# Two attention fronts, the opening and the state-space tail of a two-layer decoder block, changed in one kernel

**Profile.** How to read it: one execution, slowest core, us unless ns; L and a number is a source line. 1 busy time by engine, 2 the same in 40 slices (tenths; PEclk the granted TensorE clock), 3 DMA queues, 4 the chain that set the end, 5 groups by cost and what they waited for, 6 DMA issues and landing times. The chain is left out here.

```text
span 2788.3 us, 34759 instructions
## 1 busy us (share of the span) xinstructions
PE 2408.3 (86%) x10287; PEld 892.3 (32%) x10344; DVE 2085.6 (75%) x3063; ACT 1536.6 (55%) x1850; POOL 297.7 (11%) x330
## 2 busy tenths in 40 slices
PE   5888755999999979999566579999999999997998
PEld 3555411222222224444223123333333333332443
DVE  5666678999997023344597789999999999977675
ACT  5544565776767953333343466666676766654111
POOL 4655600000000000000055000000000000000000
PEclk8988955999999989999688679999999999998998
DMA  4344498000000107766100522013113111111100
GB/s 116 129 137 136 136 154 93 25 25 25 25 23 27 31 26 190 192 192 181 25 0 5 124 65 58 27 42 92 29 30 89 43 29 29 29 35 36 80 1 8
DMA packets 186929, 190.79 MB, mean 68 GB/s; under 512 B 18496, under 2 KB 158981, under 8 KB 185473
## 3 DMA queue, kind: packets, MB, share of 16 engines
q1 hardware_dynamic: 186653, 188.97, 26.2%
q10 hardware_dynamic: 144, 0.10, 0.0%
HBM read 144.12 MB, written 41.42 MB: 67 GB/s over the span
## 5 line engine op out<-in xcount | busy, mean ns | idle before, releaser
L2520 DVE TENSOR_TENSOR y_acc<-y_acc,y_probs 128x1024 f32<-128x1024 f32 x408 | 496.5, 1217 | 34.0 <-ACT y_probs L2216 23.7
L2216 ACT ACTIVATE y_probs<-y_E,y_mask_bias 128x1024 f32<-128x1024 f32 x416 | 441.2, 1112 | 66.3 <-PE y_E L2301 47.1
L1164 ACT ACTIVATE x_probs<-x_E 128x1024 f32<-128x1024 f32 x408 | 396.8, 1021 | 137.0 <-PE x_E L1210 134.3
L1305 DVE TENSOR_REDUCE x_maxima<-x_M 128x1 f32<-128x496 f32 x676 | 420.5, 668 | 25.4 <-PE x_M L1192 14.0
L2310 PE MATMUL y_O<-y_probs,y_values 128*64 128x512 f32 x1664 | 402.3, 604 | 0.0
L2300 PE MATMUL y_E<-y_qa,y_ks 128*128 128x512 f16 x832 | 319.5, 384 | 1.2 <-ACT y_copied L2192 1.2
L2301 PE MATMUL y_E<-y_qb,y_ks 66*128 66x512 f16 x832 | 317.7, 382 | 0.0
L2192 ACT ACTIVATE y_copied<-y_M 128x1024 bf16<-128x1024 f32 x164 | 167.9, 1024 | 209.7 <-PE y_M L2267 209.7
L2458 DVE TENSOR_REDUCE y_maxima<-y_M 128x2 f32<-128x1024 f32 (+1 forms) x195 | 238.8, 1224 | 35.6 <-PE y_M L2267 23.4
L1629 DVE TENSOR_TENSOR f_hidden<-f_act_out,f_spread 128x512 f32<-128x512 f32 x160 | 110.7, 692 | 169.5 <-ACT f_act_out L1513 161.9
L1223 PE MATMUL x_O<-x_probs,x_values 128*32 128x512 f32 x1632 | 217.3, 605 | 0.9 <-ACT x_probs L1164 0.6
(11 more groups left out here) (471 smaller groups left out, 3179.4 us busy)
## 6 DMA issues: line engine op xcount, KB each, us to landing
f_spread<-comb_dram SPq DMA_DIRECT2D x160, 256.0 KB, 3.9
y_values<-v_dram SPq DMA_DIRECT2D x208, 128.0 KB, 2.2
v_dram<-a_v_out SPq DMA_DIRECT2D x26, 512.0 KB, 2.7
k_dram<-a_k_parts SPq DMA_DIRECT2D x26, 512.0 KB, 3.4
x_values<-v_dram SPq DMA_DIRECT2D x100, 128.0 KB, 2.1
f_weights<-f_w_in SPq DMA_DIRECT2D x80, 128.0 KB, 2.3
y_ks<-k_dram SPq DMA_DIRECT2D x75, 128.0 KB, 2.9
v_dram<-a_v_out SPq DMA_DIRECT2D x26, 256.0 KB, 2.0
```

The lines of the kernel that those rows point to most:

```text
L1164: nc.scalar.activation(probs[:, n % 2, 2 * g:2 * g + 2, :], psE[:, 2 * g:2 * g + 2, :], ACT.Exp).then_inc(exped, 1)
L1305: V.tensor_reduce(maxima[:, 2 * h + j, qt, c:c + 1], psM[(2 * entry + j) % 3][:, 0:CHUNK0], AX.X, ALU.max).then_inc(max_done, 1)
L2216: A(probs[:, i, :], psE[:, 2 * (i % 2):2 * (i % 2) + 2, :].rearrange("p a b -> p (a b)"), ACT.Exp, bias=mask_bias[:, bass.ds(c * TILES_IN_ ...
L2520: ins = V.tensor_tensor(acc[:, u % 2, :], acc[:, u % 2, :], probs[:, i, :], ALU.add)
```

**Starting point.**

| what | before |
|---|---|
| median of 3 runs (lowest to highest) | 2792.28 us (2788.86 to 2794.58) |
| the profiled execution's own time | 2790.04 us |
| its span in the profile | 2788.3 us |
| busy: PE, DVE, ACT, POOL | 86%, 75%, 55%, 11% |
| 400 to 460 us: PE, DVE, ACT busy of 60 us; granted clock | 33.91, 51.21, 44.88 us; 0.50 |
| 460 to 490 us: the same of 30 us; granted clock | 15.69, 24.73, 8.33 us; 0.61 |
| 700 to 800 us: the same of 100 us; granted clock | 93.41, 93.41, 70.09 us; 1.00 |
| 2000 to 2100 us: the same of 100 us; granted clock | 97.19, 96.68, 69.25 us; 1.00 |

**Task.**

```python
# layer 0
x = x + ttt_attention(layernorm(x))          # 4 heads, chunks of 256 tokens; fast weights updated after a chunk,
                                             # each update with 5 Newton-Schulz rounds and a renormalisation
x = x + cross_attention(layernorm(x), ctx)   # 8 heads of 16; softmax over 6404 keys
x = x + moe(layernorm(x))                    # 160 experts, top 8, inner size 64
# layer 1
x = x + selective_scan(layernorm(x))         # 256 channels, 16 states, causal conv, y * silu(z), out projection
x = x + cross_attention_null(layernorm(x), ctx, mask)   # 8 heads of 64, unit-length q and k, a null key: 6405 keys
x = x + moe(layernorm(x))                    # 8 experts, top 2 per linear
# in the first mixer
q, k = rms_norm(q) * w_q, rms_norm(k) * w_k  # over 128 features
q, k = l2_normalize(q), l2_normalize(k)      # per head of 32 features
```

**Modification.** Opening: the real-key row is spread over the partitions in two loads, the first a quarter of it; the null value moves to the later group of loads. The product with the norm weights comes before the RMS factor is known, and the RMS factor is applied to the small per-head tensor and not to the large one; three helpers of eight instructions become three instructions; square roots and sigmoids on a one-column tile are placed ahead of the real ones; more context pieces go into the fills before the first update (54 for 37) and fewer into the last ones (16 for 26). First cross attention: all near keys are loaded ahead of the queries, the far keys in 32 pieces between the value loads of the units; four copy buffers for two; the first 8 pairs of unit 1 go through ScalarE copies into a buffer of their own, which VectorE folds at tiles 2, 4, 6 and 8 of unit 0. State-space tail: gating and out-projection go by channel half and not by token half. Second cross attention: 51 key tiles for 52 and 272 key columns for 512 in the last turn of the maxima; three of four unit-length products on GpSimd; the query loads in another order, with the front's matmuls waiting for four of them; the product of wq and g_norm later in VectorE's program; one more turn unrolled at the end of a unit.

```diff
@@ -91,12 +91,12 @@
 K_ROWS = ((0, 0), (16, 0), (32, 1), (48, 2), (64, 0), (80, 0), (96, 1))
 M_ROW0 = 112
 FIRST_KEYS = 16 * P
-FILLS = (("stats", 4), ("xn", 2), ("proj0", 4), ("proj1", 4), ("sums", 4), ("ms", 4), ("qk", 4), ("hs", 3),
-         ("tr0", 4), ("tr1", 4))
+FILLS = (("stats", 4), ("xn", 3), ("proj0", 4), ("proj1", 4), ("sums", 6), ("ms", 8), ("qk", 6), ("hs", 6),
+         ("tr0", 6), ("tr1", 7))
 FILLS_GRADIENT = (("fwd", 2), ("hid", 3), ("dX", 3), ("gtot", 2), ("pow", 1), ("X", 1))
 FILLS_ROUND = (("A", 2), ("A2", 2), ("Xn", 2))
 FILLS_UPDATE = (("wtot", 3), ("root", 2), ("wT", 3))
-FILLS_END = (("last0", 4), ("last1", 4), ("q_stats", 4), ("q_norm", 4), ("q_tr", 5), ("q_split", 5))
+FILLS_END = (("last0", 2), ("last1", 2), ("q_stats", 3), ("q_norm", 3), ("q_tr", 3), ("q_split", 3))
 QS_ROWS = ((0, 0), (16, 1), (32, 0), (48, 0), (64, 2), (96, 1))
 QM_PARTS = (0, 1, 0)
...
@@ -266,18 +267,19 @@
                                  (wkv1[0:CTX, :], d.wkv1[0:CTX, :]), (wkv1[CTX:, :], d.wkv1[CTX:, :])):
                     sp.dma_start(dst, src).then_inc(load_c, 16)
                 sp.dma_start(real[CTX:CTX + 1, :], d.real_keys.unsqueeze(0)).then_inc(got_real, 16)
-                sp.dma_start(real[0:CTX, :], d.real_keys.partition_broadcast(CTX)).then_inc(spread_real, 16)
+                sp.dma_start(real[0:CTX, INVERT_AT[0]], d.real_keys[INVERT_AT[0]].partition_broadcast(CTX))\
+                    .then_inc(spread_real, 16)
                 for s in range(3):
                     sp.dma_start(ctx_in[s][0:CTX, :], d.ctxT[:, 256 * s:256 * s + 256]).then_inc(got_ctx[s], 16)
-                for dst, src in ((ident[:], d.ident), (k.mhalf[:], d.mhalf), (bk0[:], d.bk0),
-                                 (null_v[:], d.null_v)):
+                for dst, src in ((ident[:], d.ident), (k.mhalf[:], d.mhalf), (bk0[:], d.bk0)):
                     sp.dma_start(dst, src).then_inc(load_c, 16)
                 for dst, src in ((qkv_w[:], d.qkv_w), (fast[:], d.fast), (block_mask[:], d.block_mask),
-                                 (lr_b[:], d.lr_b.partition_broadcast(P)),
+                                 (lr_b[:], d.lr_b.partition_broadcast(P)), (null_v[:], d.null_v),
                                  (norm_w[:], d.qk_norm_w.partition_broadcast(P)), (fast_bd[:], d.fast_bd),
                                  (w1t_bd[:], d.w1t_bd), (wq0[:], d.x0_wq), (bq0[:], d.x0_bq),
                                  (bo0[:], d.x0_bo.partition_broadcast(P))):
                     sp.dma_start(dst, src).then_inc(load, 16)
+                sp.dma_start(real[0:CTX, REST], d.real_keys[REST].partition_broadcast(CTX)).then_inc(spread_rest, 16)
                 for rows in (k.qs[80:96, :, :, :], k.qs[112:P, :, :, :]):
                     sp.dma_start(rows.rearrange("p a b n -> p (a b n)"), d.x0_zeros).then_inc(zeroed, 16)
...
@@ -467,21 +469,22 @@
                     ACTIVATE(qkv[:, t, :], B[(t + 2) % 4][:, 0:396], ACT.Copy).then_inc(s_evac, 1)
                     if t in (3, 7):
                         fill("proj0" if t == 3 else "proj1")
-                e.wait_ge(to_sqrt, 1)
-                ACTIVATE(ninit[:], wn[:], ACT.Sqrt).then_inc(from_sqrt, 1)
                 e.wait_ge(s_evac, TILES)
                 ACTIVATE(sq[:], qkv[:, :, 0:256].rearrange("p t (a b) -> p t a b", a=2), ACT.Square).then_inc(s_sq, 1)
                 fill("sums")
                 e.wait_ge(s_abs, 1)
                 ACTIVATE(le[:], la[:], ACT.Exp).then_inc(s_exp, 1)
+                e.wait_ge(s_qk, 1)
+                e.wait_ge(to_pow, 2)
+                ACTIVATE(sq[:], qk[:], ACT.Square).then_inc(s_sq, 1)
                 fill("ms")
                 e.wait_ge(s_u, 1)
                 ACTIVATE(ll[:], lu[:], ACT.Ln).then_inc(s_ln, 1)
-                e.wait_ge(s_qk, 1)
-                ACTIVATE(sq[:], qk[:], ACT.Square).then_inc(s_sq, 1)
                 fill("qk")
                 e.wait_ge(to_sqrt, 2)
-                ACTIVATE(hn[:], hs[:], ACT.Sqrt).then_inc(from_sqrt, 1)
+                ACTIVATE(ninit[:], wn[:], ACT.Sqrt)
+                ACTIVATE(hn[:], hs[:], ACT.Sqrt).then_inc(from_sqrt, 2)
+                ACTIVATE(table[:], half[:, 0:1], ACT.Sigmoid)
                 fill("hs")
                 for j in range(6):
                     e.wait_ge(s_tr3, j + 1)
@@ -517,6 +520,8 @@
                         fill("A")
                         if r < 2:
                             query_gates(c, r)
+                        if r == 2:
+                            ACTIVATE(table[:], half[:, 0:1], ACT.Sqrt)
                         fill("A2")
                         e.wait_ge(s_Xp, n + 1)
                         ACTIVATE(X[:], B[1][:, 0:192].rearrange("p (a b) -> p a b", a=3), ACT.Copy).then_inc(s_Xs, 1)
@@ -809,46 +819,42 @@
                 e.wait_ge(s_sq, 1)
                 step(V.tensor_reduce(ms[:], sq[:].rearrange("p t a b -> p (t a) b"), AX.X, ALU.add))
                 V.tensor_scalar(ms[:], ms[:], 1.0 / D, 1e-6, ALU.mult, ALU.add).then_inc(to_pow, 1)
-                fill("ms")
-                e.wait_ge(from_pow, 2)
-                step(V.tensor_tensor(qk[:], qkv[:, :, 0:256].rearrange("p t (a b) -> p t a b", a=2),
-                                     rms[:].rearrange("p (t a) -> p t a", a=2).unsqueeze(3)
-                                     .to_broadcast([P, TILES, 2, P]), ALU.mult))
-                V.tensor_tensor(qk[:].rearrange("p t a b -> p t (a b)"), qk[:].rearrange("p t a b -> p t (a b)"),
-                                norm_w[:].unsqueeze(1).to_broadcast([P, TILES, 256]), ALU.mult)\
-                    .then_inc(s_qk, 1)
                 e.wait_ge(s_exp, 1)
                 V.tensor_scalar(lu[:], le[:], 1.0, None, ALU.add).then_inc(s_u, 1)
                 e.wait_ge(s_u, 1)
                 step(V.tensor_scalar(la[:], lu[:], -1.0, None, ALU.add))
                 step(V.tensor_tensor(le[:], le[:], la[:], ALU.subtract))
                 step(V.reciprocal(la[:], lu[:]))
+                fill("ms")
+                e.wait_ge(s_sq, 2)
+                V.tensor_reduce(hs[:], sq[:].rearrange("p t a (h f) -> p (t a h) f", h=NH), AX.X, ALU.add)\
+                    .then_inc(to_sqrt, 1)
                 step(V.tensor_tensor(le[:], le[:], la[:], ALU.mult))
+                fill("qk")
                 e.wait_ge(s_ln, 1)
                 step(V.tensor_tensor(le[:], le[:], ll[:], ALU.add))
                 step(V.tensor_scalar(lz[:], lz[:], 0.0, None, ALU.max))
                 step(V.tensor_tensor(lrate[:], lz[:], le[:], ALU.add))
-                fill("qk")
-                e.wait_ge(s_sq, 2)
-                V.tensor_reduce(hs[:], sq[:].rearrange("p t a (h f) -> p (t a h) f", h=NH), AX.X, ALU.add)\
-                    .then_inc(to_sqrt, 1)
-                fill("hs")
+                e.wait_ge(from_pow, 2)
                 e.wait_ge(from_sqrt, 2)
+                by_rms = rms[:].unsqueeze(2).to_broadcast([P, 2 * TILES, NH])
+                heads = lambda v: v[:].rearrange("p (t h) -> p t h", h=NH)
+                step(V.tensor_tensor(heads(hn), heads(hn), by_rms, ALU.mult))
                 step(V.tensor_scalar(hn[:], hn[:], 1e-5, None, ALU.add))
                 step(V.reciprocal(hs[:], hn[:]))
+                step(V.tensor_tensor(heads(hs), heads(hs), by_rms, ALU.mult))
+                fill("hs")
                 qk64 = qk[:].rearrange("p t a (h f) -> p (t a h) f", h=NH)
                 V.tensor_tensor(qk64, qk64, hs[:].unsqueeze(2).to_broadcast([P, 64, DH]), ALU.mult).then_inc(s_qk, 1)
                 e.wait_ge(s_qk, 2)
 
                 def rated(out, src, j):
                     rate = lrate[:].rearrange("p t (h j) -> p t h j", j=3)[:, :, :, j]
-                    for t in range(TILES):
-                        ins = V.tensor_tensor(out[:, t, :].rearrange("p (h f) -> p h f", h=NH),
-                                              src[:, t, :].rearrange("p (h f) -> p h f", h=NH),
-                                              rate[:, t, :].unsqueeze(2).to_broadcast([P, NH, DH]), ALU.mult)
-                    return ins
-
-                rated(kl0, qk[:, :, 1, :], 0)
+                    return V.tensor_tensor(out.rearrange("p t (h f) -> p t h f", h=NH),
+                                           src.rearrange("p t (h f) -> p t h f", h=NH),
+                                           rate.unsqueeze(3).to_broadcast([P, TILES, NH, DH]), ALU.mult)
+
+                rated(kl0[:], qk[:, :, 1, :], 0)
                 fill("tr0")
                 rated(kl2, qk[:, :, 1, :], 2)
...
@@ -1045,7 +1053,8 @@
         UNITS = 4
         PAIRS = 8 * CHUNKS0
         EARLY = PAIRS // 4
-        LEAD = 12
+        LEAD, COPIED_LEAD = 12, 8
+        FOLD_AT = (2, 4, 6, 8)
         PLACE_AT, SUMS_AT, OUTPUT_AT = 46, 2, 20
...
@@ -1089,14 +1098,21 @@
                 sp.wait_ge(k.q_rest, 32)
                 sp.wait_ge(k.patched, 48)
                 sp.wait_ge(k.k1_last, 16)
-                load_keys(near, KEY_BLOCKS[1], keys_in[1])
```

(172 more changed lines are left out.)

66 lines of the change are left out of this document (39 added, 27 removed).

**Effect.** Run time went down by 2.4%.

| | before | after |
|---|---|---|
| median (lowest to highest) | 2791.59 us (2788.86 to 2794.58), 4 runs | 2725.84 us (2723.27 to 2727.32), 4 runs |
| ratio, 95% interval | | 0.9763 (0.9746 to 0.978) |
| profiled execution: its own time, span | 2790.04, 2788.3 us | 2725.06, 2723.0 us |
| busy: PE, DVE, ACT, POOL | 86%, 75%, 55%, 11% | 88%, 75%, 56%, 11% |

The kernel is 65.8 us faster, where 44 us were forecast. Laying the two traces on the same landmarks gives the stretches. Each is the difference of two start times, so apart from rounding they add up to the 65.3 us by which the span fell.

A forecast was written before the change was run, and what follows sets the result against it. No single engine bounds the kernel; each changed stretch has its own limit and the terms add: opening 8, first cross attention net 15, second attention 14, its front 6, tail 1, sum 44 us, so 2748 us, range 2726 to 2768 us.

The forecast's parts named there:

- the opening: Up to the first cross attention: shorter load wait, early table loads and no large RMS product gain 8 us, least certain term.
- The rival in the forecast: Added context pieces delay updates 20 us, key pieces delay unit 0's value loads, fold stalls scores: 2800 us; slower 0.02.
- Table loads: Opening: sigmoid and square-root tables, 1.28 us each, loaded ahead of three updates; part of the 8 us.
- Rounds of the first front: First cross attention's front: four copy buffers take most idle time out of 28 rounds, about 9 us gained.
- Lead pairs through ScalarE: First cross attention's front: eight lead pairs of 1.25 us on VectorE become ScalarE copies beside its folding, gaining 10 us.
- Folding their copies into the maxima: First cross attention, unit 0: the fold returns where VectorE and TensorE are both 93% busy, costing 4 us.
- State-space tail: The state-space tail was forecast to give 1 us.
- Front of the second cross attention: Drops the 4.11 us mask-load wait in VectorE's chain and gains a little in the query chain: 6 us.
- 51 tiles: Second cross attention: eight units each save one 2.07 us tile, less a handoff bubble at each: 14 us.

**Why the prediction was wrong.**

The kernel took 2725.84 us, 22 us less than the 2748 us forecast and just under the lower end of the range, 2726 us. The direction held and most mechanisms did; what one stretch gave was put far too low, and that is 16.8 us of the 22. The steps, by the stretches of the two traces:

**The main cause, and the step that failed: the opening was put at 8 us and gave 24.8 us.** The forecast counted table loads, a shorter chain and an earlier start, and held that pieces of the context's projection, woven into the mixer's chain of small steps, must still run when they are moved ahead of the updates, so it gave moving them no gain. They must, but that says only how much work there is and misses in what order it meets the chain. With the old placement of the pieces put back, the opening ended at 365.9 us, as in the kernel before (365.6 us): the shorter chain and the earlier loads alone gained nothing there. With the new placement alone in the kernel before, the opening ended 12.2 us earlier, at 353.4 us, and the other edits brought it from there to 340.8 us. What counts in the placement is where the pieces' cycle of four stands when the updates begin. The changed kernel has 54 pieces in front of them; with 53 it took 2750.06 us and the opening ended at 366.0 us, and with the old placement plus one piece, 38, it took 2728.64 us and the opening ended at 345.6 us. With the new chain the shift by one piece is worth 20.3 and 25.2 us of opening, the sixteen other pieces moved ahead 0 and 4.8 us; two profiles of the same opening differ by 2.6 us. With 37 or 53 in front, a piece on TensorE that reuses a bank falls into the same call as ScalarE's emptying of that bank and waits, with the chain's matmuls queued behind it: over the updates this wait is 16.8 us with 53 pieces and 7.2 us with 54 (18.2 us with 37 and 7.3 us with 38), and the chain's wait for its own first product 22.2 us with 53 and 12.3 us with 54. Which wait makes how much of the time was not isolated. The same shift lies between before and after (37 and 54 pieces), and the forecast did not see it because inside the updates no number had changed. In the old chain the shift by one piece alone was not run.

**The rival in the forecast, that pieces ahead of the first update push the chain back.** It was real and small: the first sigmoid of the updates starts 8.7 us later. It comes back behind the last update, where 2 context tiles are left and not 6: with 38 and 54 pieces in front, at the same cut of the cycle, the end stretch was 54.8 and 39.7 us and the start of the first update 73.5 and 88.7 us.

**Table loads, 1.28 us each.** Loading the square-root and sigmoid tables ahead was one of the terms, not sized alone. With the early loads left out, seven loads went back to their uses and the opening ended at 344.6 us, 3.8 us later than in the changed kernel and 1.2 us later than in the run that changed only the copy buffers of the next stage (343.4 us). So they are worth 1 to 4 us together, less than 7 x 1.28 = 9.0 us; that the others fell into time in which ScalarE waited anyway is likely and was not traced. The Trainium skill, "ScalarE: Activation LUTs", section "What ACT_TABLE_LOAD costs", gives about 1283 ns for the load and about 1380 ns more for a drain at each switch to another set. The load agrees with the 1.28 us of this trace; seven switches at that price would be 18.6 us (an estimate from the page's figures), which the opening did not show.

**Rounds of the first front, forecast 9 us, gave 16.1 us.** The mechanism was right: with two of the four copy buffers left out the rounds took 90.3 us again, as before, for 74.2 us with four. The size was off because the forecast priced VectorE's round by single instructions: 1.25 us of reduces and three merges of 0.68 us make 3.29 us, and with the 0.54 us of idle time 3.83 us, more than the 3.55 us that the round took. In the record neighbours overlap: three merges in a row take 1.83 us and not 2.04 us, and each group starts about 0.08 us before the last one ends, so the round without idle time is 2.91 us. It was not the transfers: with two buffers the DMA engines' share was 0.59 for 1.03 before, and the round stayed at 3.55 us.

**Lead pairs through ScalarE, forecast 10 us, gave 9.6 us** (25.7 us to 16.1 us from the last copy to the first exponential). Folding their copies into the maxima was forecast to cost 4 us in the first unit of this attention; that unit took 143.4 us for 136.4 us, and the three later ones the same as before within 0.2 us. The fold's five VectorE instructions sum to 5.4 us. In the five other profiles with the fold the unit took 141.1 to 141.5 us, so about 5 us stand in every profile and 2 us in this one alone. How much of it is the fold and how much the far keys' loads was not tried.

**State-space tail, forecast 1 us, gave 4.7 us.** The forecast saw the order of VectorE's products, which lets the first half of the matmuls start early. It did not see that the out-projection before ran at half the clock: the granted clock was 0.54 in those 6.8 us, and 1.00 in the 4.7 us after, so the matmuls stood 213 ns apart and then 111 ns. In the run that had the old tail and only the new placement of the context pieces, the clock was 0.70 there and the tail took 11.4 us for 12.8 us before; with the new tail it took 8.1 us in all six profiles. So at least 1.4 us of the 4.7 us come from where the half clock falls, and at most 3.3 us from the new order. An estimate from these rows: 28 of the 32 matmuls stood 213 ns apart; at 111 ns they end 2.9 us sooner, which leaves some 1.8 us for the order. The order alone was not run.

**Front of the second cross attention, forecast 6 us, gave 5.1 us.** The sum was near; its parts were not run one by one.

**51 tiles, forecast 14 us, gave 10.5 us.** An undisturbed unit became 2.0 us shorter (119.4 to 117.4 us), near the 2.07 us that the forecast took from the time of one tile. But at three handoffs between units TensorE's clock was granted at half for 3.4 us, and the last exponential of a unit and the first of the next started 5.1 us apart and not 3.4 us, 1.7 us lost each. In the runs with two copy buffers and with the old placement of the pieces there was one such handoff, and the stage took 928.2 and 928.1 us for 942.1 us, the forecast's 14 us. Over the six profiles with 51 tiles it took 928.1 to 931.8 us. The Trainium skill, "TensorE: Matmul & The Clock Gate", section "What's actually happening", says that "the default state is throttled, and activity releases the throttle". The trace agrees in so far as the half clock follows a stretch in which TensorE was busy for 1.78 of 3.40 us; the kernel before had the same 1.78 us at the same handoff and kept the full clock, so the rows show where it can fall and not when it must.

**What to carry to other kernels.**

When a background stream of small pieces is woven into a chain of short steps, its placement has two parts: how many pieces lie where, and at which member of its own cycle each step finds it. The second can outweigh the first (20 to 25 us for one piece of 220), so try every rest of the count by the cycle's length before judging a placement (here, with calls of two pieces, odd against even was what showed), and judge a shortened chain only after that, since the old placement hid all of the 12.6 us that the shorter chain was worth with the new one. Price an engine's round by what its instructions take back to back and not by adding up single ones.

**What the runs showed of the hardware.**

Three bf16 maxima of 128x992 on VectorE took 1.83 us in a row and 0.68 us when one stood alone. Half the clock doubled the distance of 128x128 fp32 matmuls from 111 to 213 ns, and which stretch gets it is not fixed: between the 51-tile units it fell on one (three profiles), two (one profile) or three (two profiles) of seven handoffs, and between the 52-tile units on none in two; one handoff of the 51-tile units stood 4.1 us apart at the full clock. In the first attention's front a DMA share of 1.03, as the profile gives it, and one of 0.59 went with the same round of 3.55 us.
